# Halved squarings, dense LSTM windows, an early part of the last normalisation, interleaved own batches and new loop order tables

**Profile.** How to read it: one execution, slowest core, us unless ns; L and a number is a source line. 1 busy time by engine, 2 the same in 40 slices (tenths; PEclk the granted TensorE clock), 3 DMA queues, 4 the chain that set the end, 5 groups by cost and what they waited for, 6 DMA issues and landing times.

```text
span 624.9 us, 14072 instructions; the slowest of 8 cores (619.0 to 624.9 us)
## 1 busy us (share of the span) xinstructions
PE 567.3 (91%) x4462; PEld 453.7 (73%) x4462; DVE 408.7 (65%) x1694; ACT 435.5 (70%) x1196; POOL 229.3 (37%) x451
## 2 busy tenths in 40 slices
PE   4999799889999999999999999999974897999993
PEld 3899788667777777877877877877753345976882
DVE  5521534788889889889889889778754344544435
ACT  1433376888988888989989989989841943547552
POOL 1212443274474374364364364454243004020001
PEclk9989999999999999999999999999997798899987
DMA  8930000011011011011011011000000000000001
GB/s 259 323 96 1 2 2 2 3 35 35 2 36 35 3 35 36 2 36 36 2 36 35 2 35 36 2 2 2 1 2 1 0 1 1 1 0 1 1 2 34
DMA packets 14008, 18.28 MB, mean 29 GB/s; under 512 B 880, under 2 KB 10864, under 8 KB 13296
## 3 DMA queue, kind: packets, MB, share of 16 engines
q1 hardware_dynamic: 13936, 17.40, 9.0%
HBM read 16.87 MB, written 0.52 MB: 28 GB/s over the span
## 4 chain that ended last, share of the span: by engine, by line
PE 61%; DVE 6%; issue 3%; POOL 3%; ACT 2%; POOLq 0%; DVEq 0%; ACTq 0%
PE bank L1115 7%; PE bank L932 7%; PE bank L887 6%; PE bank L1022 5%; PE bank L923 4%; PE bank L1006 4%; PE bank L982 4%; PE bank L993 4%; PE bank L952 3%; PE bank L874 3%; PE bank L879 3%; PE bank L964 2%; PE bank L947 2%; PE bank L909 2%; PE bank L910 2%
## 5 line engine op out<-in xcount | busy, mean ns | idle before, releaser
L659 ACT ACTIVATE Ex<-bank,nmax 128x256 f32<-128x256 f32 x256 | 118.9, 477 | 43.3 <-DVE nmax L1317 43.3
L1317 DVE CUSTOM_DVE_ANT_0 bank<-bank,MaskBias 128x256 f32<-128x256 f32 x256 | 100.8, 450 | 19.9 <-PE bank L923 19.8
L515 POOL TENSOR_TENSOR ve<-mv,eps 128x2 f32<-128x2 f32 x104 | 22.3, 214 | 161.9 <-DVE mv L1271 161.5
L516 POOL TENSOR_TENSOR rs<-ve,nhalf 128x2 f32<-128x2 f32 x104 | 72.7, 699 | 8.2
L932 PE MATMUL bank<-ident,Ex 128*128 128x128 f32 x512 | 72.6, 275 | 1.7 <-ACT Ex L659 1.3
L672 ACT ACTIVATE PTs<-bank 128x512 f32<-128x512 f32 x128 | 66.6, 627 | 0.7 <-POOL Hall L503 0.7
L932 PEld LDWEIGHTS bank<-ident,Ex 128*128 128x128 f32 x512 | 58.6, 141 | 6.7 <-ACT Ex L659 5.2
L659 ACT ACTIVATION_READ_ACCUMULATOR Ex<-bank,nmax 128x1 f32 x256 | 53.5, 209 | 0.0
L1268 DVE BATCH_NORM_STATS2 bn<-bank 128x6 f32<-128x128 f32 x144 | 35.4, 288 | 21.5 <-PE bank L964 9.3
L503 POOL TENSOR_TENSOR Hall<-rows,Yt 128x512 f32<-128x512 f32 x16 | 20.9, 1308 | 58.9 <-ACT Yt L609 58.9
L923 PE MATMUL bank<-QK 32*128 32x256 f32 x512 | 36.7, 398 | 5.6 <-ACT PTs L672 5.2
(11 more groups left out here) (241 smaller groups left out, 1399.1 us busy)
## 6 DMA issues: line engine op xcount, KB each, us to landing
Tring<-in_xT SPq DMA_DIRECT2D x16, 256.0 KB, 2.8
Xring<-in_x SPq DMA_DIRECT2D x16, 256.0 KB, 3.3
Hall<-in_xT SPq DMA_DIRECT2D x1, 2048.0 KB, 17.5
weights<-in_weights SPq DMA_DIRECT2D x1, 1152.0 KB, 10.2
Hall<-in_xT SPq DMA_DIRECT2D x1, 1024.0 KB, 11.9
Wih<-in_L_gnn_WihT SPq DMA_DIRECT2D x1, 1024.0 KB, 20.1
Whh<-in_L_gnn_WhhT SPq DMA_DIRECT2D x1, 1024.0 KB, 22.7
Hall<-in_xT SPq DMA_DIRECT2D x1, 768.0 KB, 8.0
```

The source lines that it names most:

```text
L516: return g.tensor_tensor(out_, tmp, nhalf[:, 0:n_], ALU.pow)
L659: e = a.activation(Ex[h][:, j, :], Hd[h][:, j * N:(j + 1) * N], ACT.Exp, scale=-1.0, bias=nmax[:, h, j:j + 1], accum_out=rsum[par][:, h, j ...
L1317: e = d.tensor_tensor_reduce(o, o, MaskBias[:, j, :], -1.0, LARGEST, ALU.add, ALU.min, nmax[:, h, j:j + 1])
```

**Old kernel.**

| what | value |
|---|---|
| time, median of 3 (lowest to highest) | 633.09 us (632.96 to 651.59) |
| the profiled execution: time, span of the slowest core | 626.74 us, 624.9 us |
| TensorE (PE) busy | 567.3 us, 91% |
| VectorE (DVE), ScalarE (ACT), GpSimd (POOL) busy | 408.7, 435.5, 229.3 us |
| squarings, 18 to 62 us | PE busy 43.16 of 44.00 us, PE clock 0.94 |
| drain of the loop, 441 to 464 and 464 to 485 us | PE busy 19.25 of 23.00 and 10.73 of 21.00 us |
| second product of block 1, 485 to 516.6 us | PE busy 30.18 of 31.60 us, PE clock 0.90 |
| own batches, 516.6 to 562 us | PE busy 39.57 of 45.40 us |
| LSTM, 562 to 613 us | PE busy 48.47 of 51.00 us |
| last normalisation and store, 613 to 625 us | PE busy 1.58 us, DVE busy 6.88 of 12.00 us |

**Computes.**

```python
# block 0: needs the largest eigenvalue of adj; attention with 4 heads, MLP
lam_max = eigvalsh(L)[-1] + 1e-08
L_norm = 2.0 * L / lam_max - eye(N)
h = relu(_layernorm((L_norm @ x) @ Wc + bc, g1, be1)); x1 = h + x
# masked softmax attention of x1, then x2 = layernorm(x1 + o), gelu MLP, layernorm
# block 1: batch norm over all 32 batches (every core needs all of them)
agg = einsum('nm,bmd->bnd', A_hat, features)
h = relu(_batchnorm(agg @ W1.T + b1, g1, be1))
out = _batchnorm(h @ W2.T + b2, g2, be2)
# block 2: one-head masked attention, then a graph refinement
# block 3: two graph convolutions, then for p = 1..4 an LSTM over windows of p rows
for p in range(1, MAX_SKIP + 1):
    wins = h[:, :nw * p, :].reshape(Bv * nw, p, Hd)
    last = _lstm_last(Wih[p - 1], Whh[p - 1], bih[p - 1], bhh[p - 1], wins)
    h = h.at[:, arange(nw) * p + (p - 1), :].set(last.reshape(Bv, nw, Hd))
```

**Modification.**

- Squarings: the product is symmetric. Only the upper blocks are computed; the block below the diagonal is a transposition of the copied upper one, put in the middle of the batch products that follow, and a third copy by ScalarE.
- Block 1: the first piece of the second product is cut in two, and the scale and shift are formed with fewer dependent steps.
- Own batches: tables in which a step of one batch stands between steps of others.
- LSTM: for p = 3 and 4 GpSimd copies the windows after the first into dense tiles (`near`), which TensorE reads.
- Last norm: columns whose row number is not 3 modulo 4 are finished during the p = 4 units; only a quarter is left. The kept input goes through DRAM (`kept`, `Xq`) so that rows come grouped by four.
- Batch loop: other tables for all engines.

```diff
+PIECES = [(0, N), (N, CH)] + [(c * CH, (c + 1) * CH) for c in range(1, NCH)]
 STREAMS = 2
 SB = OWN // STREAMS
 SKIP = 4
+LAST = SKIP - 1
 GATES = 4
+CLOSED = [3, 4]
...
 ORDER_A = {
-    "PE": [("l1", -9), ("v", -3), ("P2", -4), ("P0", -4), ("x1t", -2), ("P1", -4), ("wo", -5), ("P3", -4),
-        ("qk", -2), ("S", -3), ("agg", -7), ("PV", -4), ("x2t", -5), ("w1", -6), ("v", -2), ("w1", -5),
-        ("wo", -4), ("x1t", -1), ("w2", -6), ("P1", -3), ("P3", -3), ("w2", -5), ("P0", -3), ("l1", -8),
-        ("P2", -3), ("qk", -1), ("S", -2), ("x2t", -4), ("PV", -3), ("agg", -6)],
-    "ACT": [("S1", -4), ("R", -5), ("S2", -4), ("agg", -8), ("S0", -4), ("v", -3), ("S3", -4), ("x1t", -2),
-        ("P0", -4), ("P1", -4), ("P2", -4), ("P3", -4), ("l1", -9), ("qk", -2), ("S1", -3), ("agg", -7),
-        ("S3", -3), ("R", -4), ("gelu", -6), ("v", -2), ("gelu", -5), ("x1t", -1), ("S0", -3), ("S2", -3),
-        ("P1", -3), ("P3", -3), ("P0", -3), ("P2", -3), ("qk", -1), ("l1", -8)],
-    "DVE": [("rec", -6), ("bnH", -12), ("z1", -3), ("st2", -7), ("u1", -1), ("n2", -7), ("S1", -5), ("S3", -5),
-        ("st1", -1), ("z1", -2), ("e2", -7), ("bnH", -11), ("oT", -6), ("S2", -5), ("S0", -5), ("st2", -6),
-        ("u1", 0), ("st3", -8), ("t4", -8), ("n2", -6), ("u4", -8), ("st3", -7), ("st4", -8), ("t4", -7),
-        ("rec", -5), ("u4", -7), ("S1", -4), ("e2", -6), ("S2", -4), ("S0", -4), ("st4", -7), ("S3", -4),
-        ("oT", -5), ("st1", 0)],
-    "POOL": [("rs3", -7), ("rs4", -8), ("xn", -8), ("rs1", -1), ("xb3", -6), ("rs4", -7), ("xn", -7),
-        ("x1", -2), ("rs1", 0), ("rs2", -5), ("rs2", -4), ("rs3", -6), ("x1", -1), ("xb3", -5)],
+    "PE": [("x2t", -9), ("w1", -10), ("v", -6), ("w1", -9), ("wo", -8), ("x1t", -5), ("P1", -7), ("w2", -10),
+        ("P3", -7), ("w2", -9), ("P2", -7), ("l1", -12), ("P0", -7), ("qk", -5), ("S", -6), ("x2t", -8), ("PV", -7),
+        ("agg", -10), ("l1", -11), ("v", -5), ("P2", -6), ("P0", -6), ("x1t", -4), ("P1", -6), ("wo", -7),
+        ("P3", -6), ("qk", -4), ("S", -5), ("agg", -9), ("PV", -6)],
+    "ACT": [("gelu", -6), ("v", -2), ("gelu", -5), ("S2", -3), ("x1t", -1), ("S0", -3), ("P1", -3), ("P3", -3),
+        ("P2", -3), ("P0", -3), ("l1", -8), ("qk", -1), ("S1", -2), ("R", -3), ("S2", -2), ("agg", -6), ("S0", -2),
+        ("v", -1), ("S3", -2), ("x1t", 0), ("P0", -2), ("P2", -2), ("P1", -2), ("P3", -2), ("l1", -7), ("qk", 0),
+        ("agg", -5), ("S3", -1), ("S1", -1), ("R", -2)],
+    "DVE": [("e2", -8), ("S2", -6), ("S0", -6), ("S3", -6), ("st4", -9), ("st1", -2), ("oT", -7), ("z1", -3),
+        ("rec", -6), ("st2", -7), ("u1", -1), ("n2", -7), ("S3", -5), ("S1", -5), ("S2", -5), ("e2", -7), ("oT", -6),
+        ("S0", -5), ("bnH", -11), ("st1", -1), ("st2", -6), ("z1", -2), ("u1", 0), ("bnH", -10), ("st3", -8),
+        ("t4", -8), ("n2", -6), ("u4", -8), ("st3", -7), ("st4", -8), ("t4", -7), ("rec", -5), ("u4", -7), ("S1", -4)],
+    "POOL": [("rs3", -18), ("x1", -13), ("xb3", -17), ("rs3", -17), ("rs1", -11), ("rs4", -18), ("xn", -18),
+        ("rs4", -17), ("x1", -12), ("xn", -17), ("rs2", -15), ("rs1", -10), ("xb3", -16), ("rs2", -14)],
     "SP": [("ldx", 0)]}
 
 LATE = {
-    "PE": {("x1t", 0): 1, ("qk", 0): 1, ("qk", 1): 1, ("v", 1): 1, ("P3", 0): 1, ("S", 1): 1, ("PV", 0): 1,
-        ("wo", 0): 1, ("P3", 1): 1},
-    "ACT": {("x1t", 0): 1, ("v", 0): 1, ("qk", 1): 1, ("S3", 0): 1, ("P1", 0): 1, ("qk", 2): 1, ("S3", 1): 1,
-        ("x1t", 3): 1, ("S1", 3): 1},
-    "POOL": {("x1", 1): 2, ("rs1", 3): 1, ("x1", 2): 1, ("rs1", 4): 1, ("rs2", 0): 2, ("x1", 3): 1}}
+    "PE": {("P0", 0): 1, ("P1", 1): 1, ("P2", 0): 1, ("qk", 0): 1, ("qk", 1): 1, ("qk", 2): 1, ("v", 2): 1,
+        ("x1t", 0): 2},
+    "ACT": {("S0", 0): 1, ("S1", 0): 1, ("S3", 3): 1, ("qk", 2): 1, ("v", 0): 1, ("v", 2): 1, ("x1t", 0): 2,
+        ("x1t", 2): 1},
+    "POOL": {("rs1", 1): 1, ("rs1", 2): 1, ("rs1", 3): 1, ("rs1", 4): 1, ("rs2", 0): 2, ("x1", 2): 2}}
 
...
 ORDER_D = {
     "PE": [("x", 0), ("x", 1), ("x", 2), ("x", 3), ("zt", 0), ("zt", 1), ("zt", 2), ("zt", 3), ("yt", 0), ("yt", 1),
-        ("yt", 2), ("yt", 3), ("qk", 0), ("qk", 1), ("qk", 2), ("qk", 3), ("s", 0), ("s", 1), ("s", 2), ("s", 3),
-        ("v", 0), ("v", 1), ("v", 2), ("v", 3), ("p", 0), ("p", 1), ("p", 2), ("p", 3), ("pv", 0), ("pv", 1),
-        ("pv", 2), ("pv", 3), ("g", 0), ("g", 1), ("g", 2), ("g", 3), ("a0", 0), ("a0", 1), ("a0", 2), ("a0", 3),
-        ("u0", 0), ("u0", 1), ("u0", 2), ("u0", 3), ("u1", 0), ("u1", 1), ("u1", 2), ("u1", 3), ("a1", 0), ("a1", 1),
+        ("qk", 0), ("yt", 2), ("qk", 1), ("yt", 3), ("qk", 2), ("s", 0), ("qk", 3), ("s", 1), ("s", 2), ("v", 0),
+        ("s", 3), ("v", 1), ("v", 2), ("v", 3), ("p", 0), ("p", 1), ("p", 2), ("p", 3), ("pv", 0), ("pv", 1),
+        ("pv", 2), ("pv", 3), ("g", 0), ("g", 1), ("g", 2), ("g", 3), ("a0", 0), ("a0", 1), ("a0", 2), ("u0", 0),
+        ("a0", 3), ("u0", 1), ("u0", 2), ("u0", 3), ("u1", 0), ("u1", 1), ("u1", 2), ("u1", 3), ("a1", 0), ("a1", 1),
         ("a1", 2), ("a1", 3)],
-    "ACT": [("z", 0), ("z", 1), ("z", 2), ("z", 3), ("yt", 0), ("yt", 1), ("yt", 2), ("yt", 3), ("qk", 0), ("qk", 1),
-        ("qk", 2), ("qk", 3), ("s", 0), ("s", 1), ("s", 2), ("s", 3), ("p", 0), ("p", 1), ("p", 2), ("p", 3),
-        ("a0", 0), ("a0", 1), ("a0", 2), ("a0", 3), ("u0", 0), ("u0", 1), ("u0", 2), ("u0", 3), ("sig", 0),
+    "ACT": [("z", 0), ("z", 1), ("z", 2), ("z", 3), ("yt", 0), ("yt", 1), ("qk", 0), ("yt", 2), ("qk", 1), ("yt", 3),
+        ("qk", 2), ("s", 0), ("qk", 3), ("s", 1), ("s", 2), ("s", 3), ("p", 0), ("p", 1), ("p", 2), ("p", 3),
+        ("a0", 0), ("a0", 1), ("a0", 2), ("u0", 0), ("a0", 3), ("u0", 1), ("u0", 2), ("u0", 3), ("sig", 0),
         ("a1", 0), ("a1", 1), ("a1", 2), ("a1", 3)],
-    "DVE": [("zt", 0), ("zt", 1), ("zt", 2), ("zt", 3), ("n5", 0), ("n5", 1), ("n5", 2), ("n5", 3), ("s", 0),
-        ("s", 1), ("s", 2), ("s", 3), ("v", 0), ("v", 1), ("v", 2), ("v", 3), ("wo", 0), ("wo", 1), ("wo", 2),
-        ("wo", 3), ("g", 0), ("g", 1), ("g", 2), ("g", 3), ("n6", 0), ("n6", 1), ("n6", 2), ("n6", 3), ("u0", 0),
+    "DVE": [("zt", 0), ("zt", 1), ("n5", 0), ("zt", 2), ("n5", 1), ("zt", 3), ("n5", 2), ("n5", 3), ("s", 0),
+        ("s", 1), ("s", 2), ("v", 0), ("s", 3), ("v", 1), ("v", 2), ("v", 3), ("wo", 0), ("wo", 1), ("wo", 2),
+        ("wo", 3), ("g", 0), ("g", 1), ("n6", 0), ("g", 2), ("n6", 1), ("g", 3), ("n6", 2), ("n6", 3), ("u0", 0),
         ("u0", 1), ("u0", 2), ("u0", 3), ("u1", 0), ("u1", 1), ("u1", 2), ("u1", 3)],
     "POOL": [("zt", 0), ("zt", 1), ("zt", 2), ("zt", 3), ("yt", 0), ("yt", 1), ("yt", 2), ("yt", 3), ("g", 0),
-        ("g", 1), ("g", 2), ("g", 3), ("n6", 0), ("n6", 1), ("n6", 2), ("n6", 3)]}
+        ("g", 1), ("g", 2), ("g", 3)]}
...
+        at += [(start + UNIT * u + SECOND, 2, s, f, (s,)) for u, f in after]
...
+            for b in range(OWN):
+                sp.wait_ge(dc["x6"], b + 1)
+                sp.dma_start(kept.rearrange("b (j p) d -> b p j d", p=P)[b], x6[b][:]).then_inc(s_kept[b // SB], 16)
+            by_fours = "(s b) (m q) d -> s (b m) q d"
             for s in range(STREAMS):
-                sp.wait_ge(e_["y"], s + 1)
-                sp.dma_start(out.rearrange("(q b) (j p) d -> q p (b j) d", b=SB, p=P)[s], u7[s][:])\
-                  .then_inc(st_out, 16)
-            sp.wait_ge(st_out, 16 * STREAMS)
+                sp.wait_ge(s_kept[s], 16 * SB)
+                sp.dma_start(Xq[s][:], kept.rearrange(by_fours, b=SB, q=SKIP)[s]).then_inc(s_near[s], 16)
+            for n_, part_ in enumerate([slice(0, LAST), slice(LAST, SKIP)]):
+                for s in range(STREAMS):
+                    sp.wait_ge(e_[s]["y"], n_ + 1)
+                    sp.dma_start(out.rearrange(by_fours, b=SB, q=SKIP)[s][:, part_, :], u7[s][:, part_, :])\
+                      .then_inc(st_out, 16)
+            sp.wait_ge(st_out, 16 * 2 * STREAMS)
...
-            def n6(b):
-                g.wait_ge(dc["x6"], b + 1)
-                g.tensor_copy(X[:, b, :, :], x6[b][:]).then_inc(gc["save"], 1)
-
-            own_batches("POOL", {"zt": zt, "yt": n5, "g": gg, "n6": n6})
-
-            for s in range(STREAMS):
-                g.wait_ge(e_["st"], s + 1)
-                root(rsE[s][:], mvE[s][:, :, 1], veE[s][:], SB * J).then_inc(e_["rs"], 1)
+            own_batches("POOL", {"zt": zt, "yt": n5, "g": gg})
+
+            for p in CLOSED:
+                for st in range(1, p):
+                    for s in range(STREAMS):
+                        g.wait_ge(L_dve[s]["h"], UNITS.index((p, 0)))
+                        g.tensor_copy(shaped(near[s][p, st], p), windows(s, p, st)).then_inc(L_pool[s], 1)
+
+            for n_, part_ in enumerate([slice(0, LAST), slice(LAST, SKIP)]):
+                for s in range(STREAMS):
+                    g.wait_ge(e_[s]["st"], n_ + 1)
+                    root(rsE[s][:, part_], mvE[s][:, part_, 1], veE[s][:, part_], part_.stop - part_.start)\
```

(196 more changed lines are left out.)

9 lines of the change are left out of this document (1 added, 8 removed).

**After the run.** The edit saved 2.8% of the run time.

The changed kernel takes 616.83 us (median of 4, 615.28 to 617.57), against 634.77 us for the kernel before in the same comparison. The ratio is 0.9724, with a 95% interval of 0.9666 to 0.9781: faster. The ratio leaves out executions in which one die ran slower at a lower clock, so it is not quite the quotient of the medians.

A forecast was written before the change was run, and what follows sets the result against it. The batch loop was taken as bound by TensorE and given nothing; savings of 3 + 6.6 + 4 + 1.7 + 1.5 = 16.8 us off 633.1 gave 616.3 us, predicted as 616.5 us, between 611 and 622 us.

The forecast's parts named there:

- The squarings: 15 squarings: four of eight passes halved, two transposition passes added; 0.2 us less each, 3 us, unless ScalarE's third copy delays.
- The LSTM windows: LSTM: dense copies save 2.6 us at stride 3 and 5.5 us at stride 4, less 1.5 us; 6.6 us.
- The end: After the last hidden state: a quarter of the old work is left, 4 us less.
- Scale and shift, first piece: Normalised product: splitting its first piece and shortening two scale-and-shift chains give 1.7 us.
- own batches: Own batches: interleaving them gives 1.5 us.
- The batch loop: Batch loop: reordering the same work gives nothing; the chain that drains it could move a few us either way.
- the way to end slower: Batch loop: new order makes TensorE wait 1.5 us in each of 16 turns, costing 24 us; slower by over 2% 0.03.

**Why the prediction was right in its sum, and where a step of it missed.**

The forecast was 16.8 us less; it is 17.9 us by the medians of the first chip and 15.0 us where no core had the 0.81 clock. The main cause: less work for TensorE on the path that sets the end, above all in the LSTM, whose units at p = 3 and 4 fell from 36.5 to 29.4 us, and less serial work behind the last hidden state (11.1 to 7.8 us). On a chip where no core of the profile fell to a clock of 0.81, the kernel before took 623.82 us and the changed one 608.86 us. Undone one at a time, each against the changed kernel: the halved squarings are worth 3.2 us of the time (612.04 us with full squarings); the early part of the last normalisation 3.2 us (612.09 us with all of it at the end); the dense copies of the LSTM windows 5.9 us of their stages (615.91 us without them, on another chip, where the kernel before took 625.07 us); the interleaved own batches 3.1 us of their stage. The new loop tables took 2 to 3 us back.

The forecast was right in its sum because the stages outside the loop gave about 17.5 us (3.5 in and right behind the squarings, 7.2 in the LSTM, 3.3 at the end, 0.9 in scale and shift, 2.7 in the own batches), near the 16.8 us forecast for them with errors both ways, and the loop, which was put at nothing, took 2 to 3 us of it. A part of what those stages gave was no term of the forecast, but fewer stretches at TensorE's lower clock (below); that the sum still holds is in part luck.

**The squarings.** Forecast: four of eight passes halved and a transposition added, 0.2 us less for each of 15, 3 us in all, if ScalarE's third copy does not delay the next one. They went from 49.5 to 46.8 us, and back to 49.8 us with full squarings; the stretch right behind them gained another 0.8 us (64.6 against 65.4 us). In the trace the third copy ends within 0.1 us of the start of the next squaring.

**The LSTM windows.** Forecast: 2.6 us at stride 3, 5.5 us at stride 4, less 1.5 us as VectorE gets the early normalisation. At p = 3 the units went from 15.85 to 13.2 us (2.6 us). At p = 4 they would go from 20.7 to 14.7 us (6.0 us, as the run with the whole normalisation at the end shows) and stand at 16.15 us with the early part in them: it costs 1.4 us. The 6.0 us are not the stride alone. In the kernel before all eight cores had 3.4 us at a granted clock of 0.50 between 590 and 601 us, which falls into the p = 4 units; the changed kernel had none there on any core. The stretch on core 4 (us, busy us and count by engine, granted clock), and eight passes over the hidden state inside it and behind it:

```profile
590.90:594.30 3.40, 3.40 (x18) 3.38 (x17) 0.70 (x3) 1.57 (x5) 0.00 (x0) 0.50 0.00 0
```

```profile
593.23 1.57 PE L1115 MATMUL bank<-ht,Whh 128*128 128x128 f32 x8
...
596.44 1.07 PE L1115 MATMUL bank<-ht,Whh 128*128 128x128 f32 x8
```

An estimate from these two rows: the stretch cost some 0.5 us, which leaves 5.5 us for the stride, the size forecast. Eight passes over windows now take what those over the dense hidden state do (changed kernel, the other chip, p = 3 and p = 4):

```profile
579.75 1.32 PE L1162 MATMUL bank<-near,Wih 128*128 128x170 f32 x8
...
587.93 1.06 PE L1162 MATMUL bank<-near,Wih 128*128 128x128 f32 x8
```

Before, both took 1.98 us, and with the strided reads put back they took 1.98 us again. The Trainium skill, "SBUF — State Buffer", section "Door 1: The DMA port swizzle", in the note on SBUF cachelines, says that a read pays when it crosses into a new line of 16 bytes, and that a stride is free up to 4 fp32 elements. With the first the trace agrees: at a stride of 4 elements every read is in a new line, and eight passes took 1.98 us against 1.06 us. With the second it does not, neither at 4 elements nor at 3 (1.98 us against 1.32 us); the measurement decides.

**The end.** Forecast: 4 us less behind the last hidden state, as a quarter of the work is left. From the last product to the end it went from 11.1 to 7.8 us; with all of the normalisation at the end it took 11.9 us. That is 3.3 us, nearly the size forecast.

**Scale and shift, first piece; own batches.** Forecast 1.7 and 1.5 us. The two scale-and-shift chains gave 0.7 and 0.2 us and the second product, whose first piece is split, nothing that stands out from the changes of its clock: about 1 us. The own batches gave 2.7 us, from 38.9 to 36.2 us: more than forecast, but not by the order alone. With the old order every core had at least 3.4 us at a granted clock of 0.50 there; with the new one 13 of 48 cores in six profiles had such a stretch, and those of them without the 0.81 clock took 37.4 to 37.7 us, against 38.9 to 39.0 us on cores of the kernel before with the same 3.4 us and no 0.81 clock in this stage. Like against like, the order is worth some 1.5 us, the size forecast, and the missing stretch the rest. It makes up for the scale and shift, which is luck: no term of the forecast is about this clock.

**The batch loop: the step that missed.** Forecast: reordering the same work changes nothing, as TensorE is busy for 22.84 of 23.16 us of a turn. It changed two things. The time from the last squaring to the scores of batch 4 fell from 68.8 to 64.6 us, which was not foreseen; 3.4 us of it are the tables', as it was 68.05 us with the old ones in the changed kernel. And each turn grew from 23.2 to 23.6 us, 4.8 us over 24 batches, as TensorE came to wait for GpSimd's `Xn` (5.5 us in total) and ScalarE's `V` (3.5 us); the last batches added 0.6 us. The drain's 0.8 us are not shown to be a loss, as it lies between 39.3 and 42.2 us on the cores of one execution. With the old tables put back those waits were gone, the turns took 278.5 instead of 283.2 us, and the kernel was at 0.9716 of the one before instead of 0.9763. A TensorE that is busy for 22.84 of 23.16 us leaves at most 0.3 us to win in a turn, but an order can lose more than that there; "the same work" was read as "the same time", though its direction had been named as the way to end slower, at 1.5 us a turn.

**The absolute time.** 616.5 us was forecast and 616.83 us measured, but the hit rests partly on the chip. The fall of 16.8 us was subtracted from 633.09 us. The terms were read from a profile whose own execution had a time of 626.74 us, near the 623.82 and 625.07 us of the two other chips: the profiled execution was hardly throttled, and those behind the median were slower. Those executions left no trace, so what slowed them is open. In the changed kernel's profile six of the eight cores ran at a granted clock of 0.81 from about 528 us to the end of their products, while cores 2 and 3 stayed at full clock. That took some 9 us in the own batches and the LSTM (614.0 against 604.8 us of span). Eight passes over dense windows at p = 4 on a throttled core:

```profile
597.45 1.24 PE L1162 MATMUL bank<-near,Wih 128*128 128x128 f32 x8
```

against 1.06 us at full clock. The recurrence hides a part: the p = 4 units took 17.0 instead of 16.15 us. The Trainium skill, "TensorE: Matmul & The Clock Gate", Part 1, describes a peak-current limiter that takes a whole die to a clock of 13/16. The level agrees with the trace, 0.81; that it takes the whole die does not, as cores 0 and 1 had it and cores 2 and 3 of the same die had not.

Whether the denser changed kernel draws this clock on is open. In a profile without it the ratio was 0.9763 (0.9746 to 0.9779), with it 0.9724 (0.9666 to 0.9781); the intervals overlap, so a cost of the change by the clock is not seen. The kernel before had the same clock in its trace for 15 us on some cores. No further profile shows the clock. On one of the two other chips single executions of both had cores with mean granted clocks down to 0.81 and 0.86 (two of seven of the kernel before, three of twelve of versions of the changed one); they left no trace. So the low clock is not the changed kernel's alone, but a share of it is neither shown nor ruled out.

**What to carry to other kernels.**

Price a change per stage, by passes where TensorE is the bound and by the serial chain where nothing runs beside it; here such terms, from single rows, came within 1 us for the squarings, the windows and the end. A new order in a loop whose bounding engine is 98% busy has almost nothing to win inside the turn; here it won 3.4 us in the fill and lost 4.7 us in the turns. Look at fill, turn and drain one by one, and at which engine hands over last. Compare the granted clock of both kernels in each stage before a saving is put down to the edit: here 1.3 us of the own batches' gain and some 0.5 us of the LSTM's went with the lower clock. Work moved off the end into a recurrence is not free where the recurrence is short of slack: 4.1 us saved cost 1.4 us.

**What the runs showed of the hardware.**

- Eight passes over 170 columns of stride 3 and over 128 columns of stride 4 took the same 1.98 us. Dense, they took 1.32 and 1.06 us. The windows span about the same bytes in a partition, 2,040 and 2,048.
- A granted clock of 0.81 held for 79 to 84 us on six cores, two cores of one die stayed free of it, and on two other chips no core showed it in six profiles. In the four executions of the changed kernel on the first chip six, six, two and four cores had the lower mean clock (0.958 to 0.962 against 0.981 to 0.986), always in the pairs 0 and 1, 2 and 3, 4 and 5, 6 and 7; the unchanged kernel took 634.77 us on the first chip and 623.82 and 625.07 us on the others.
- At a granted clock of 0.50 eight dense passes of 128 columns took 1.57 instead of 1.07 us, only partly inside the stretch. With the own batches in the old order all 16 cores of two profiles had such a stretch soon after the second product, with the interleaved order 13 of 48 cores of six profiles.
